# First attention blocks in f32 on row tiles, and the FFN's end moved across the stage border

**Profiler page.** One profiled execution on the slowest core, in us unless ns is written; L12 is line 12 of the kernel. 1 busy time (PEld: TensorE's weight loads), 2 busy tenths in 40 slices (PEclk: granted clock), 3 DMA queues, 4 the chain that ended last, 5 costly groups with the idle time before them and its releaser, 6 DMA issues.

```text
span 3797.5 us, 112181 instructions
## 1 busy us (share of the span) xinstructions
PE 2953.9 (78%) x44524; PEld 2280.8 (60%) x44524; DVE 2100.2 (55%) x5626; ACT 1089.7 (29%) x2279; POOL 721.5 (19%) x815
## 2 busy tenths in 40 slices
PE   1778778778778778778778788899999998867763
PEld 1456555555555555555555565677777777756662
DVE  5666666666666666666666665344444444433334
ACT  2333333333333333333333332111111111114431
POOL 4212212212222212212212211111111111102210
PEclk9779889889889989989889888888888888889997
DMA  4111111111111111111111102000000000027777
GB/s 143 34 36 34 33 41 33 33 41 33 33 40 34 33 41 33 36 39 32 42 32 32 46 28 82 13 14 12 12 12 12 12 12 13 16 78 224 226 208 213
DMA packets 105241, 201.38 MB, mean 53 GB/s; under 512 B 13336, under 2 KB 41504, under 8 KB 103968
## 3 DMA queue, kind: packets, MB, share of 16 engines
q1 hardware_dynamic: 93728, 173.85, 15.3%
q0 software_dynamic: 6528, 17.87, 1.2%
q10 hardware_dynamic: 4608, 4.20, 0.3%
HBM read 167.51 MB, written 28.35 MB: 52 GB/s over the span
## 4 chain that ended last, share of the span: by engine, by line
PE 66%; DVE 18%; issue 8%; DMA 4%; ACT 3%; DVEq 0%; SPq 0%; POOL 0%; POOLq 0%; ACTq 0%
PE ps L356 17%; PE ps L1169 9%; PE ps L1241 5%; PE ps L717 4%; PE ps L734 4%; PE ps L1214 3%; PE ps L1496 3%; DVE mem L1073 3%; DVE neg_max L1068 3%; PE ps L713 2%; PE ps L738 2%; DMA y_pairs<-mem,pair_u 2%; PE ps L784 2%; PE ps L1505 2%; PE ps L1234 2%
## 5 line engine op out<-in xcount | busy, mean ns | idle before, releaser
L356 PE MATMUL ps<-mem 128*128 128x32 f16 (+3 forms) x5196 | 473.0, 245 | 40.0 <-DVE mem L1775 36.0
L356 PEld LDWEIGHTS ps<-mem 128*128 128x128 f16 x5196 | 391.0, 98 | 95.1 <-DVE mem L1775 36.1
L1169 PE MATMUL ps<-xt,mem 128*128 128x128 f32 x3072 | 367.5, 278 | 14.7 <-ACT xt L1268 14.7
L1169 PEld LDWEIGHTS ps<-xt,mem 128*128 128x128 f32 x3072 | 352.1, 193 | 24.3 <-ACT xt L1268 22.0
L1073 DVE RECIPROCAL mem<-ps 128x64 f32<-128x64 f32 x256 | 142.5, 557 | 279.3 <-PE ps L738 279.3
L436 POOL TENSOR_TENSOR mem<-mem 128x514 f16<-128x514 f32 x136 | 159.2, 1172 | 561.1 <-ACT mem L431 561.1
L791 ACT ACTIVATE mem<-ps 128x512 f32<-128x512 f32 (+3 forms) x320 | 178.8, 559 | 258.0 <-PE ps L356 129.2
L1089 POOL TENSOR_TENSOR rstd<-var_eps,neg_half 128x1 f32<-128x1 f32 x128 | 70.2, 548 | 865.5 <-DVE var_eps L905 865.5
L850 ACT ACTIVATE mem<-ps 128x512 f32<-128x512 f32 x256 | 152.1, 594 | 284.1 <-PE ps L717 284.1
L1241 PE MATMUL ps<-mem 128*128 128x256 f32 x512 | 198.4, 571 | 44.7 <-DVE mem L1358 44.7
L685 PE MATMUL ps<-mem 64*128 64x257 f32 x1024 | 164.7, 422 | 49.9 <-DVE neg_max L1068 49.9
(11 more groups left out here) (266 smaller groups left out, 5882.8 us busy)
## 6 DMA issues: line engine op xcount, KB each, us to landing
mem<-in_experts SPq DMA_DIRECT2D x72, 512.0 KB, 3.7
mem<-in_ctx_t SPq DMA_DIRECT2D x136, 257.0 KB, 3.6
mem<-in_ctx_n SPq DMA_DIRECT2D x136, 256.0 KB, 2.9
mem<-in_experts SPq DMA_DIRECT2D x72, 259.0 KB, 2.8
mem<-x_sorted SPq DMA_DIRECT2D x72, 128.5 KB, 2.2
mem<-y_pairs SPq DMA_DIRECT2D x32, 256.0 KB, 3.9
x<-in_x_tok SPq DMA_DIRECT2D x34, 128.0 KB, 2.0
x_mid<-x SPq DMA_DIRECT2D x32, 128.0 KB, 1.7
```

Source lines behind the costliest of these rows:

```text
L356: last = pe.matmul(dst, a, b, start=start and i == 0 and j == 0, stop=stop and i == n - 1 and j == 2)
L1169: last = pe.matmul(dst[:, i * P:(i + 1) * P], w2(name, C, n)[:, kc, oc * P:(oc + 1) * P], xt_f[:, kc], start=(kc == 0), stop=(kc == 1))
```

**Old kernel.**

- median of 3 runs: 3797.93 us (3792.13 to 3812.2)
- the profiled execution: 3799.34 us
- its span, first to last instruction: 3797.5 us
- mean granted clock of PE, of full speed: 0.89
- DVE, ACT, POOL busy: 55%, 29%, 19% of the span

**Reference program.**

```python
x = x + _L0_xattn_ref(_layernorm(x), ctx_1024, Wq, bq, Wk, bk, Wv, bv)     # scores / sqrt(256), softmax over 257 keys
x = x + _L0_attn_ref(_layernorm(x), qkv_w, qkv_b, o_w, o_b)                # 16 heads, causal within 32 tokens
x = x + _L0_ffn_ref(_layernorm(x), w_gate, w_up, w_down)
#   _act_quant(x): scale = 127 / max|x| of a row; clip(round(x * scale), -128, 127) / scale
#   _bitlinear(silu(_bitlinear(x, w_gate)) * _bitlinear(x, w_up), w_down)
x = x + _L1_xattn_ref(ctx_1024, _layernorm(x), w_q, w_kv, w_out, b_out)    # latents = tokens, 16 heads over 257 keys
x = x + _L1_attn_ref(...)
x = x + _L1_ffn_ref(...)
```

**Change tried.**

- Cross attention and self attention of the first part work in f32: weights, activations, probabilities and context rows are no longer split, and one f32 product stands where three f16 passes stood. The q0 operand and the transposed context of the cross-attention scores stay f16 pairs. `ctx_n` and `ctx_l` are loaded straight to where they are used, without staging; the loads wait for the a1 of the lane's tile.
- Self attention: scores by 32 products on 32-row tiles (even and odd heads masked with `parity`, the causal mask added by two bf16 products on PE), probabilities normalised before the transposes, values by 32 products of 32 rows and 32 columns, and a selection by `parity`. The masks and block forms that DVE and ACT wrote are gone.
- Second cross attention: `scores` takes f16 copies of queries and keys (ACT writes them), one pass. The last value is written four times, each masked to the rows of its sequence, so that the last key's products run on 128 rows. The turned scores stay f32.
- The border: DVE's gating product, maximum, scaling and rounding move from `vector2` to the end of `vector1`. `hqt` and the FFN's output stay in the second part. The clip at -128 goes, and some one-column steps are merged.
- All `ORDER` strings of the first half and of the join are new. SP's loads come in the order ctx_t, ctx_l, ctx_n, x. Setup: only xkv is split; the combined q-k weight is made in f32.

The core of the diff:

```diff
     "selfattn": dict(
-        tensor="xt_ps2 qk_ps v_ps self_s self_pt o2g_ps o2_ps self_y".split(),
+        tensor="xt_ps2 qk_ps v_ps self_s self_pt o2_ps self_y".split(),
...
     "first": dict(
-        tensor=("yyyoyoyoyoyoooyoyoyoooooyoooooooyooooooyooooyooyoooooyoyyyy"),
+        tensor=("ooyoyyooyooyooyyooooyooyoooyooyooooyoyooyooooooyyooyyoooyo"),
-        vector=("yyyyoooyoooyoooyoooyyyyyyyoyooyoooyyyyyyoyoooyyyyoyyoyoyyooyooyooyyoyooyyyyyooyooyyyyooyooyyooyyyyyooyyyyoyoyoyyoyyyoo"),
+        vector=("yyyyoyooooooyyyyyoyyoooyyyoyyoyooooyoooyooyoyyyyooyyooyyyyoyoyyyooyyyyooyyooyyooooyoyyyyyyyo"),
...
+        def by_feature(pe, dst, weight, act, chunks):
+            for i, oc in enumerate(chunks):
+                for kc in range(C):
+                    last = pe.matmul(dst[:, i * P:(i + 1) * P], weight[:, kc, oc * P:(oc + 1) * P], act[:, kc], start=(kc == 0), stop=(kc == 1))
+            return last
...
             def load_n(sp, new, b, first=False):
-                if b >= 2 or not first:
-                    sp.wait_ge(s[f"ctx_n_gpsimd{lane}"], total(new, NB, b - 1))
-                sp.dma_start(stage_n[:, b % 2, :], ctx_n[bass.ds(source(new, first), 1), b].rearrange("t p n -> (t p) n")).then_inc(s[f"n_in{b % 2}_{lane}"], 16)
+                if not first and b == 0:
+                    sp.wait_ge(*at(previous(new), "a1_ps"))
+                sp.dma_start(ctx_nf[:, b].rearrange("p m d -> p (m d)"), ctx_n[bass.ds(source(new, first), 1), b].rearrange("t p n -> (t p) n")).then_inc(
+                    s[f"n_in{lane}"], 16)
...
                 for c in range(C):
                     cols = slice(c * P, (c + 1) * P)
-                    product(pe, ps[:, 2, cols], [((ctx_lp[:, 0, cols], ctx_lp[:, 1, cols]), (pt1[:, 0, 256:384], pt1[:, 1, 256:384]))], stop=False)
+                    pe.matmul(ps[:, 2, cols], ctx_lf[:, cols], pt1[:, 256:384], start=True, stop=False)
                     for b in range(NB):
                         for m in range(2):
                             toks = slice(m * P + SEQ * b, m * P + SEQ * (b + 1))
-                            last = product(pe, ps[:, 2, c * P + SEQ * b:c * P + SEQ * (b + 1)],
-                                           [((ctx_np[:, 0, b, m, cols], ctx_np[:, 1, b, m, cols]), (pt1[:, 0, toks], pt1[:, 1, toks]))],
-                                           start=False, stop=(b == NB - 1 and m == 1))
+                            last = pe.matmul(ps[:, 2, c * P + SEQ * b:c * P + SEQ * (b + 1)], ctx_nf[:, b, m, cols], pt1[:, toks],
+                                             start=False, stop=(b == NB - 1 and m == 1))
...
+                need("qe")
+                need("qe_act")
+                for j in range(2):
+                    pe.matmul(ps[:, 2 + j, 0:D], identb[:, :], causal_b[:, :].unsqueeze(1).to_broadcast([P, 8, SEQ]), start=True, stop=False)
+                for c in range(C):
+                    for b in range(NB):
+                        for r in range(4):
+                            rows = slice(SEQ * r, SEQ * (r + 1))
+                            last = pe.matmul(ps[64 * (r % 2):64 * (r % 2) + 64, 2 + r // 2, c * P + SEQ * b:c * P + SEQ * (b + 1)],
+                                             qe[rows, c, b].rearrange("p e q -> p (e q)"), qk_f[rows, 2 + c, SEQ * b:SEQ * (b + 1)],
+                                             start=False, stop=(c == 1 and b == NB - 1))
...
                 def keys(b):
                     if b == 0:
-                        need("vl_f")
+                        need("vl_f", NB)
...
                 def scores(u):
+                    need("k4_h", b + 1)
                     for i in range(2):
-                        last = pe.matmul(ps[:, 2 * c + i, 0:KEYS], queries(c, b, i), kp[64 * i:64 * i + 64, c, b, :], start=True, stop=True)
+                        last = pe.matmul(ps[:, 2 * c + i, 0:KEYS], qbd16[64 * i:64 * i + 64, c, b].rearrange("p h q -> p (h q)"),
+                                         kp16[64 * i:64 * i + 64, c, b, :], start=True, stop=True)
...
-                                    rows = slice(SEQ * b, SEQ * (b + 1))
-                                    last = pe.matmul(dst, ones32[rows, :] if one else vl[rows, feats], plast[rows, i, c, part],
+                                    last = pe.matmul(dst, ones32[:, b] if one else vl[:, b, feats], plast[:, i, c, part],
                                                      start=False, stop=bool(one))
...
-                act.activation(vl, ps[:, 0, 0:D], ACT.Copy, scale=1.0 / SEQ).then_inc(*did("vl_f"))
-                yield
+                for b in range(NB):
+                    act.activation(vl[:, b], ps[:, 0, 0:D], ACT.Copy, scale=quad32[:, b:b + 1]).then_inc(*did("vl_f"))
+                    yield
+                act.wait_ge(*at(t, "qbd4", 4))
+                act.activation(qbd16.rearrange("p c b h q -> p (c b h q)"), qbd_f.rearrange("p c b h q -> p (c b h q)"), ACT.Copy).then_inc(*did("q4_h"))
+                yield
+                for b in range(NB):
+                    act.wait_ge(*at(t, "k4_f", b + 1))
+                    act.activation(kp16[:, :, b], kp[:, :, b], ACT.Copy).then_inc(*did("k4_h"))
+                    yield
...
-                dve.tensor_scalar(xq, xq, -128.0, None, ALU.max).then_inc(*did("xq"))
-                yield
-                assert made[0] == VECTOR_CHAIN[1], made[0]
-
-            def vector2(dve, t):
-                made, need, then, pause, lo, normalise, normalised_t, _ = vector_steps(dve, t, 2)
                 for i in range(2):
                     cols = slice(512 * i, 512 * (i + 1))
                     need("tanh", i + 1)
...
-                dve.tensor_scalar(hq, hq, -128.0, None, ALU.max).then_inc(*did("hq"))
-                yield
+                dve.tensor_scalar(hq, rq3, ROUND, 127.0, ALU.subtract, ALU.min).then_inc(*did("hq"))
+                yield
+                assert made[0] == VECTOR_CHAIN[1], made[0]
+
+            def vector2(dve, t):
+                made, need, then, pause, normalise, normalised = vector_steps(dve, t, 2)
                 yield from then(dve.tensor_scalar(small[:, 16:17], small[:, 13:14], ffn_inv[:, 2:3], 1.0 / 127.0, ALU.mult, ALU.mult))
                 need("ffn_y")
```

523 lines of the change are left out of this document (194 added, 329 removed).

**After the run.** New time over old: 0.953, so faster.

The changed kernel takes 3621.55 us (median of 4 runs, 3615.54 to 3657.77), the kernel before 3795.26 beside it: ratio 0.953, interval 0.9483 to 0.9577. Forecast were 3613 us in a range of 3490 to 3725. The profiled execution took 3621.12, its span is 3619.3.

The account below looks back on a forecast made before the run. PE was taken as the engine to watch (busy 78%, 66% of the chain), with stretch E, where PE idles, as the gain. 105.3 + 31 x 65.7 + 1470.7 + 1.8 = 3614.5, median 3613 us; range 3490 to 3725.

Parts of the forecast that it names:

- signs of being wrong: Whole change: E over 10 us, a1 costing 2, clock holding through the output loop, or PE waiting on copies in B.
- E, 16.1 to 6.2: Seventh reciprocal of the output loop to next hq transposing: gating and quantisation spread into the loop, clip gone, -9.9 us.
- A, 25.1: Hq transposing to end of keys: 22.95 to 25.1 us, context values 4.0, +0.5 for low clock at its start.
- The clock in D, +2.8: Output loop, first to seventh reciprocal: the clock falls in many periods, 2 units at 1.38 us more each.
- C, 4.5: Last scores and maxima to first reciprocal: 3.95 us plus 0.6 for transposes of self probabilities before the first values.
- B, 8.6 + 0.7: Scores and maxima: DVE sets the pace, 8.6 us unchanged, one-pass scores gain zero; 0.7 for a clock fall.
- Behind the last period, 0 (bounds -4 and +4): Everything after the 31 periods, 1470.7 us: no change, as scores save PE time but x_4 and weight loads come later.
- Setup and first tile, -21: Before the first period, 126.3 to 105.3 us: -9 from less weight splitting, -12 from the first tile running alone.
- the first (no fall in the loop, 3505): Rival: the clock doesn't fall in the output loop, period 62.2 us, total 3505; chance 0.26.
- The second (slower): Rival: the clock falls in B and stays low through all of D, period 79 us, total 4025; chance 0.07.
- The third (xq late): Rival: xq misses its transposes after unit 4, period 70, 3747 us; chance 0.12 shared with a long fall that still gains.
- The fourth: Rival: small products are slow, 31 ns each, self values take 2.0 us, period 66.8, total 3647; chance 0.05.

Follow-up runs that it names:

- spread_undone: Changed kernel with the younger tile's gate and up products, both tanh and gating put back behind the output loop; 3828 us, ratio 1.0051.
- values_first: Changed kernel with one context-attention values product moved between the transposing of hq and the FFN's output product; 3623 us, ratio 0.9506.
- y4_thrice: Changed kernel with the context attention's output projection issued three times, same inputs and destination; 3562 us, ratio 0.9359.
- last_key_32: Changed kernel with the last key's output-loop products back on 32 rows, the four scaled copies still made; 3674 us, ratio 0.9653.
- padded kernels: Satisfied PE waits added between the halves: 128 instructions in the changed kernel, 3607 us (0.9473); 64 in the kernel before, 3904 us (1.0251).
- filled: Changed kernel with one values product moved behind the transposing of hq and the output projection issued three times; 3543 us, ratio 0.9308.

**Why the prediction was right, point by point.**

The time is right within 0.3%. The mechanism is right in E, which carries the gain, and wrong in three places, which cancel: the clock in D, the clock in A and C, and the second half. That the sum comes out so near is luck. Of the prediction's own signs of being wrong one came: the clock holds through the loop.

- **E, 16.1 to 6.2: right,** measured 6.23, by the steps of the walk. "spread_undone" shows that 5.4 of the 10.7 saved are the gate and up products moved among the units; the rest is not taken apart. The clip, q0 and a normalisation left the serial chain besides, and the selection takes 0.48 us instead of 1.33.
- **A, 25.1: the work about right, the term too small by 2.3.** Context values 4.2 us where 4.0 were counted, so the row of 8 columns was the right one to lean on: an f32 product does not get cheaper with few columns. The 1.03 us of the copy behind the hq transposes were overlooked; covering it ("values_first") brought 0.36 a period, which is not clear of the noise. The step that failed is "+0.5 (bounds -0.5 and 2)" for the clock at A's start: with E quiet and 4.2 us of narrow products in A, the low clock costs 3.2 ("y4_thrice": 24.19 at 1.00), of which the walk held at most 1.9.
- **The clock in D, +2.8: wrong.** The step was to carry the join's fall over the earlier trace rows to three units with the same gap. The changed kernel's D runs at 1.00 in all 31 periods, since the last key's products no longer run on 32 rows; "last_key_32" brings the fall back. I counted that edit's 0.1 a unit and did not ask what it does to the clock. I also read the loop before as one that never falls; the table's 18.15 for D, against 17.81 in most periods, holds three periods that did (22.2, 19.4 and 22.2 us).
- **C, 4.5: right at the full clock** (4.53), and 5.8 in the periods where the clock falls on the way there. I looked for a fall in B and in D, not between.
- **B, 8.6 + 0.7: right in size, wrong in reason.** "Zero" for one-pass scores should have been 1.64 of relief for PE, without which the projections moved there would have made PE the pace. No fall of the clock begins in B before its last 0.2 us.
- **Behind the last period, 0 (bounds -4 and +4): wrong by 27.** The bounds were drawn around what is computed there. From the last rounding to the second half's first tile it is 4.4 shorter; the second half is 29.8 longer, with issue waits of 37.6 us in the two lines, where the kernel before had 4.4. Not the waits alone but waits and clock together make the difference, as the padded kernels show. Why the kernel before has none of the short waits stays open.
- **Setup and first tile, -21: 3 too much** (-18.0); why is not shown.

The rivals: the first (no fall in the loop, 3505) was right on D and wrong on the period, whose clock falls in A and C. The Trainium skill, TensorE: Matmul & The Clock Gate, section HAM oscillation, on which that rival leaned, tells of falls in waits between bursts. "filled" differs, for there 16 falls begin in the midst of PE work with no idle time over 0.2 us in the 9 us before. The second (slower) had its price from the join and no place here. The third (xq late) did not come: in the whole execution xq's transposing waited for DVE only once, for 4.3 us, in the first tile, which runs alone. The fourth is refuted by the row of L567: 64 products in 0.84, 13 ns each.

**What to carry to other kernels.**

Ask of each edit what it does to the clock, not only what it costs at the full one: a run of narrow f32 products or products on few rows can slow what stands behind it, and breaking the former up with wide products was worth 2.7 us of 65 here. But follow the new order along every queue, since the same cut first made a wait of 2.0. Work moved off a serial stretch is worth what that stretch was worth, provided the place where it lands has slack on that engine after all the change's other moves. When a part that you did not touch gets slower, look for issue waits, instruction packets and the granted clock before you look for data.

**What the hardware showed that was not expected.**

- A loop's time can hang on where its instructions lie: 64 instructions that do nothing, ahead of it, made the kernel before slower by 2.5%, with issue waits of up to 3.1 us in every other tile, a granted clock of 0.86 instead of 0.90 there, and 407 instruction packets instead of 290.
- The granted clock fell in the midst of unbroken PE work, during f32 products with 32 columns, in 16 of the 31 periods of "filled", and nowhere near the f16 passes of the same values before.
- The same loop, with the same idle 0.94 us in a unit, kept 1.00 in all periods with its last products on full rows and fell in 16 of 31 with them on 32 rows.
